# First stage of a three-part layer: rotations in groups of sixteen heads, two separate waits for their results, and an exchange issued one unit sooner

### What is the reference?

```python
# h: (16, 128, 1024); x: (16, 128, 64, 2) complex coefficients
def s4d(log_dt, C, B, inv_A_real, A_imag, L):          # H = 128, N = 64, L = 1024
    dt = exp(log_dt)
    Cc = C[..., 0] + 1j * C[..., 1]
    A = -exp(inv_A_real) + 1j * A_imag
    dtA = A * dt[:, None]
    Cc = (B[..., 0] + 1j * B[..., 1])[None] * Cc * (exp(dtA) - 1.0) / A
    V = exp(dtA[:, :, None] * arange(L))
    return 2.0 * einsum('chn,hnl->chl', Cc, V).real
h = s4d(log_dt, x, B, inv_A_real, A_imag, 1024)        # first stage
h = h + attention(layernorm(h), Wq, bq, Wk, bk, Wv, bv, Wo, bo)   # 32 heads of 32, causal
h = h + ffn(layernorm(h), gate, up, down)              # 2752 wide, quantized, with rank-32 terms
```

### What was edited?

Before unit 0 VectorE rotates only heads 0 to 15, with the coefficients copied to PSUM and the temporary in PSUM. For heads 16 to 63 GpSimd makes a1 in groups of sixteen heads (after units 1, 3 and 5) and VectorE a2 (at steps 0, 2 and 4). Heads 64 to 127 stay on GpSimd, later by two units. The waits for a1 and a2 are separate semaphores counted by group. GpSimd no longer waits for the second half's phases before unit 0. The first operation of the second half's phases (step times turn) goes from one instruction on VectorE to 32 on ScalarE; the last table of the second half is made in two quarters. The small product of mean and inverse deviation goes from ScalarE to VectorE, a Sqrt is executed once ahead of the units, the first mean is taken at the start of step 1, and the exchange of the maximum is issued after the store of unit 9 in place of unit 10.

```diff
--- before.py
+++ after.py
@@ -81,6 +81,7 @@
 TAB = 2 * TI + TJ
 STEPS_OF = [P * k for k in range(TI)] + [TJ * k for k in range(TI)] + list(range(TJ))
 HALF_H = H // 2
+LEAD_H = 2 * UH
 
 
 def ssm_and_norm(nc, ssm, cr, ci, h0_dram, xn_hi, xn_lo, ident, w_first, wv_first, b_first, first, rooms):
@@ -129,13 +130,17 @@
             phase_ps = [tables_only.enter_context(nc.psum_tensor(f"phase_ps{k}", [P, HALF_H, TAB], F32)) for k in two]
         ps = [st.enter_context(nc.psum_tensor(f"ssm_ps{s}", [P, UH // 2, P], F32)) for s in two]
         v_second = st.enter_context(nc.psum_tensor("v_second", [P, UH // 2 * P], F32))
-        cuts = st.enter_context(nc.psum_tensor("cuts", [P, 2, 2 * UH, TI], F32))
+        cuts_room = st.enter_context(nc.psum_tensor("cuts", [P, 4, UH * P // 8], F32))
+        cuts = cuts_room[:, 0:2, :].rearrange("p s (h k) -> p s h k", k=TI)
+        ab_ps = cuts_room[:, 2, :].rearrange("p (k h) -> p k h", k=2)
+        at_ps = cuts_room[:, 3, :].rearrange("p (h k) -> p h k", k=TI)
         pt = st.enter_context(nc.psum_tensor("n_pt", [P, KT, P], F32))
         pn = st.enter_context(nc.psum_tensor("n_pn", [P, KT, P], F32))
 
         s_in, s_c, s_const, s_dve, s_re, s_im, s_expm, s_square, s_pool, s_ab, s_turn = (
             sem("a_" + n) for n in ("in", "c", "const", "dve", "re", "im", "expm", "square", "pool", "ab", "turn"))
-        s_mag, s_phase, s_cos, s_trig, s_tab, s_a = (sem("a_" + n) for n in ("mag", "phase", "cos", "trig", "tab", "a"))
+        s_mag, s_phase, s_cos, s_trig, s_tab = (sem("a_" + n) for n in ("mag", "phase", "cos", "trig", "tab"))
+        s_taken, s_angle, s_a1, s_a2, s_ready = (sem("a_" + n) for n in ("taken", "angle", "a1", "a2", "ready"))
         s_v1, s_v, s_wp, s_wd, s_mm, s_tr, s_tok, s_mean, s_sq, s_std, s_rs, s_nrm, s_trn, s_hi, s_lo, s_cut, s_nrd = (
             sem("a_" + n) for n in ("v1", "v", "wp", "wd", "mm", "tr", "tok", "mean", "sq", "std", "rs", "nrm", "trn", "hi", "lo", "cut", "nrd"))
         s_out, s_ev = ([sem(f"a_{n}{s}") for s in two] for n in ("out", "ev"))
@@ -160,6 +165,13 @@
                 eng.wait_ge(s_nrd, u - by_dve[0] + 1)
             elif u >= 0:
                 eng.wait_ge(s_nrm, u + 1)
+
+        def ready(u):
+
+            return 1 + u * UH // LEAD_H if u < UNITS // 2 else HALF_H // LEAD_H + 1
+
+        def leads(g):
+            return slice(g * LEAD_H, (g + 1) * LEAD_H)
 
         def each(lag, k):
 
@@ -176,7 +188,7 @@
             for u in range(UNITS):
                 sp.wait_ge(s_tok, u + 1)
                 sp.dma_start(h0_dram[:, channels(u), :], tok[u % 2][:]).then_inc(s_out[u % 2], 16)
-                if u == UNITS - 6:
+                if u == UNITS - 7:
                     first.exchange(sp, 0)
             for s in two:
                 sp.wait_ge(s_out[s], 8 * UNITS)
@@ -240,40 +252,47 @@
             pool.wait_ge(s_ab, 4)
             pool.wait_ge(s_c, 32)
 
-            def rotations(part):
-
-                hs = heads(1)
-                e_re, e_im = tab1[:, hs, 0:TI], tab2[:, hs, 0:TI]
-                a_, b_ = bc(a[:, hs], TI, 2), bc(b[:, hs], TI, 2)
+            def first_rotation(hs, part):
+
                 if part == 0:
-                    pool.wait_ge(s_tab, 4)
-                    chain.mark(tt(a1[:, hs, :], a_, e_re, ALU.mult))
+                    chain.mark(tt(a1[:, hs, :], bc(a[:, hs], TI, 2), tab1[:, hs, 0:TI], ALU.mult))
                 if part == 1:
-                    chain.after(tt(at[:, hs, :], b_, e_im, ALU.mult))
+                    chain.after(tt(at[:, hs, :], bc(b[:, hs], TI, 2), tab2[:, hs, 0:TI], ALU.mult))
                 if part == 2:
-                    tt(a1[:, hs, :], a1[:, hs, :], at[:, hs, :], ALU.add).then_inc(s_a, 1)
-                if part == 3:
-                    pool.wait_ge(s_a, 3)
-                    chain.mark(tt(a2[:, hs, :], b_, e_re, ALU.mult))
-                if part == 4:
-                    chain.after(tt(at[:, hs, :], a_, e_im, ALU.mult))
-                if part == 5:
-                    tt(a2[:, hs, :], a2[:, hs, :], at[:, hs, :], ALU.subtract).then_inc(s_a, 1)
+                    tt(a1[:, hs, :], a1[:, hs, :], at[:, hs, :], ALU.add).then_inc(s_a1, 1)
+
+            def second_rotation(hs, part):
+
+                if part == 0:
+                    pool.wait_ge(s_a1, ready(UNITS - 1))
+                    chain.mark(tt(a2[:, hs, :], bc(b[:, hs], TI, 2), tab1[:, hs, 0:TI], ALU.mult))
+                if part == 1:
+                    chain.after(tt(at[:, hs, :], bc(a[:, hs], TI, 2), tab2[:, hs, 0:TI], ALU.mult))
+                if part == 2:
+                    tt(a2[:, hs, :], a2[:, hs, :], at[:, hs, :], ALU.subtract).then_inc(s_a2, 1)
 
             for u in range(UNITS):
                 s, ch, cut = u % 2, channels(u), channels(u, 0, CUT)
-                pool.wait_ge(s_tab, 2 if u < UNITS // 2 else 4)
-                pool.wait_ge(s_trig, 2)
+                pool.wait_ge(s_tab, 2 if u < UNITS // 2 else 5)
                 if u >= 2:
                     pool.wait_ge(s_mm, 2 * (u - 1))
                 nc.gpsimd.tensor_tensor(four(v[s], TJ), bc(tab1[:, ch, TI:2 * TI], TJ, 3), bc(tab1[:, ch, 2 * TI:TAB], TI, 2),
                                         ALU.mult).then_inc(s_v1, 1)
-                pool.wait_ge(s_a, 2 if u < UNITS // 2 else 4)
+                pool.wait_ge(s_a1, ready(u))
                 nc.gpsimd.tensor_tensor(four(w[s][0], C), bc(a1[:, ch, :], C, 3), bc(cre[:, ch, :], KT, 2), ALU.mult)
+                pool.wait_ge(s_a2, ready(u))
                 nc.gpsimd.tensor_tensor(four(w[s][1], C)[:, 0:CUT], bc(a2[:, cut, :], C, 3), bc(cim[:, cut, :], KT, 2),
                                         ALU.mult).then_inc(s_wp, 1)
-                if 1 <= u < 7:
-                    rotations(u - 1)
+                if u in (1, 3, 5):
+                    for part in range(3):
+                        first_rotation(leads((u + 1) // 2), part)
+                if 3 <= u < UNITS // 2:
+                    pool.wait_ge(s_tab, 5)
+                if 3 <= u < 6:
+                    first_rotation(heads(1), u - 3)
+                if u in (6, 7):
+                    for part in ((0,) if u == 6 else (1, 2)):
+                        second_rotation(heads(1), part)
 
             pool.wait_ge(s_v, UNITS)
             pool.wait_ge(first.s_scale_v, 1)
@@ -336,6 +355,11 @@
             for k, step in enumerate(STEPS_OF):
                 last = nc.scalar.activation(mag[:, :, k], t[2][:], ACT.Exp, scale=float(step))
             last.then_inc(s_mag, 1)
+            act.wait_ge(s_im, 1)
+            act.wait_ge(s_taken, 1)
+            for k, step in enumerate(STEPS_OF):
+                last = nc.scalar.activation(phase_ps[1][:, :, k], t[3][:, heads(1)], ACT.Copy, scale=float(step))
+            last.then_inc(s_angle, 1)
             act.wait_ge(s_const, 3 + 15)
             i, j1, j0 = slice(0, TI), slice(TI, 2 * TI), slice(2 * TI, TAB)
             quarter = half[5]
@@ -351,6 +375,9 @@
                 act.wait_ge(s_cos, k + 1)
                 nc.scalar.activation(phase_ps[k][N:P, :, j0], tab2[N:P, hs, j0], ACT.Sin, scale=-TWO_PI, bias=quarter[N:P, :]).then_inc(s_trig, 1)
 
+            nc.scalar.activation(std[0][:], eps[:], ACT.Sqrt).then_inc(s_ready, 1)
+            act.wait_ge(s_ready, 1)
+
             def columns(u, part):
 
                 act.wait_ge(s_mm, 2 * u + part + 1)
@@ -370,7 +397,7 @@
 
             def squares(u):
                 act.wait_ge(s_mean, u + 1)
-                act.wait_ge(s_tab, 4)
+                act.wait_ge(s_tab, 5)
                 if u >= 2:
                     act.wait_ge(s_trn, u - 1)
                 nc.scalar.activation(nrm[u % 2], tok[u % 2][:], ACT.Square, bias=minus_mean[u % 2][:],
@@ -382,7 +409,6 @@
 
             def normalise(u):
                 act.wait_ge(s_rs, u + 1)
-                nc.scalar.activation(rs[u % 2][:, 1:2], minus_mean[u % 2][:], ACT.Copy, scale=rs[u % 2][:, 0:1]).then_inc(s_turn, 1)
                 act.wait_ge(s_turn, u + 1)
                 nc.scalar.activation(nrm[u % 2], tok[u % 2][:], ACT.Identity, scale=rs[u % 2][:, 0:1], bias=rs[u % 2][:, 1:2]).then_inc(s_nrm, 1)
 
@@ -449,7 +475,11 @@
 
             def phases(k):
                 hs, turn = heads(k), phase_ps[k]
-                chain.after(tt(turn[:], bc(turns[:, hs] if k == 0 else t[3][:, hs], TAB, 2), bc(steps[:], HALF_H, 1), ALU.mult))
+                if k == 0:
+                    tt(turn[:], bc(turns[:, hs], TAB, 2), bc(steps[:], HALF_H, 1), ALU.mult).then_inc(s_taken, 1)
+                    dve.wait_ge(s_taken, 1)
+                else:
+                    dve.wait_ge(s_angle, 1)
                 chain.after(ts(tab1[:, hs, :], turn[:], MAGIC, MAGIC, ALU.add, ALU.subtract))
                 chain.after(tt(turn[:], turn[:], tab1[:, hs, :], ALU.subtract))
                 chain.mark(ts(tab1[:, hs, pair].bitcast(I32), turn[:, :, pair].bitcast(I32), 0x7FFFFFFF, None, ALU.bitwise_and))
@@ -471,44 +501,45 @@
```

(67 more changed lines are left out.)

### Where does the old version spend its time?

One profiled execution on the slowest core, in us unless ns is written; L12 is line 12 of the kernel. 1 busy time (PEld: TensorE's weight loads), 2 busy tenths in 40 slices (PEclk: granted clock), 3 DMA queues, 4 the chain that ended last, 5 costly groups with the idle time before them and its releaser, 6 DMA issues.

```text
span 1878.2 us, 31695 instructions
## 1 busy us (share of the span) xinstructions
PE 1779.6 (95%) x12772; PEld 970.3 (52%) x12772; DVE 1310.0 (70%) x1758; ACT 741.9 (40%) x1065; POOL 977.1 (52%) x683
## 2 busy tenths in 40 slices
PE   0897999999999999999999999999999999999999
PEld 0786565665666656545554344444444444444444
DVE  8885677777787887855656866775665555377775
ACT  4694334334433444422114544544444443112221
POOL 6881334434334344522360576675668776468672
PEclk9998999999999999999999999999999999999999
DMA  2232111210122221144432333343546453633531
GB/s 100 54 87 68 45 58 17 66 36 21 49 76 65 77 61 62 68 156 166 163 117 79 101 109 127 108 128 101 180 146 207 150 164 104 229 106 141 175 116 68
DMA packets 102705, 194.93 MB, mean 104 GB/s; under 512 B 14304, under 2 KB 75488, under 8 KB 92064
## 3 DMA queue, kind: packets, MB, share of 16 engines
q1 hardware_dynamic: 102560, 192.90, 32.1%
HBM read 135.72 MB, written 56.11 MB: 102 GB/s over the span
## 4 chain that ended last, share of the span: by engine, by line
PE 75%; DVE 10%; POOL 3%; issue 2%; ACT 2%; DMA 0%; DVEq 0%; ACTq 0%
PE acc L1572 13%; PE acc L1574 13%; PE acc L1740 9%; PE acc L1705 4%; PE ps_p L1364 4%; PE ps_p L1366 3%; PE ps_p L1365 3%; PE acc L1478 3%; PE acc L1480 3%; PE acc L1479 3%; PE ps_t L1391 3%; PE ps_p L1380 2%; PE ps_p L1381 2%; PE ps_p L1382 2%; PE ps_l L1581 2%
## 5 line engine op out<-in xcount | busy, mean ns | idle before, releaser
L1218 POOL TENSOR_TENSOR prob<-prob,mx 128x1024 f32<-128x1024 f32 x64 | 121.4, 1898 | 365.6 <-DVE mx L2169 365.6
L1364 PE MATMUL ps_p<-x_hi,w_qk 128*128 128x512 f16 x512 | 194.7, 380 | 0.0
L1365 PE MATMUL ps_p<-x_lo,w_qk 128*128 128x512 f16 x512 | 194.0, 379 | 0.0
L1366 PE MATMUL ps_p<-x_hi,w_qk 128*128 128x512 f16 x512 | 194.0, 379 | 0.0
L1271 POOL TENSOR_TENSOR hidden<-up,hidden 128x512 f16<-128x512 f32 x80 | 91.1, 1161 | 142.3 <-ACT hidden L1998 142.1
L1223 POOL TENSOR_TENSOR prob<-prob,sm 128x1024 f32<-128x1024 f32 x64 | 120.2, 1897 | 52.9 <-DVE sm L2176 52.9
L1380 PE MATMUL ps_p<-w_v,x_hi 128*128 128x256 f16 x512 | 140.4, 274 | 4.1 <-PEq L916 2.8
L1832 ACT ACTIVATE pth<-ps_t 128x512 f16<-128x512 f32 x128 | 76.1, 595 | 163.8 <-PE ps_t L1391 163.7
L1381 PE MATMUL ps_p<-w_v,x_hi 128*128 128x256 f16 x512 | 140.3, 274 | 0.0
L1382 PE MATMUL ps_p<-w_v,x_lo 128*128 128x256 f16 x512 | 140.3, 274 | 0.0
L2421 DVE SCALAR_TENSOR_TENSOR up<-acc,gu_scale,up 128x512 f32<-128x512 f32 x120 | 90.0, 750 | 61.5 <-PE acc L1574 61.0
(11 more groups left out here) (399 smaller groups left out, 4546.1 us busy)
## 6 DMA issues: line engine op xcount, KB each, us to landing
q_raw<-in_gu_q SPq DMA_DIRECT2D x42, 1024.0 KB, 6.2
hid_parts<-hidden_parts SPq DMA_DIRECT2D x16, 1376.0 KB, 7.0
hidden_parts<-hidden SPq DMA_DIRECT2D x42, 512.0 KB, 3.5
down_raw<-in_down_q SPq DMA_DIRECT2D x22, 512.0 KB, 3.6
w_raw<-in_w_qk SPq DMA_DIRECT2D x8, 1024.0 KB, 4.8
h_tokens<-n_tok SPq DMA_DIRECT2D x16, 512.0 KB, 3.7
o_parts<-ot SPq DMA_DIRECT2D x32, 256.0 KB, 2.3
wv_raw<-in_w_o SPq DMA_DIRECT2D x8, 1024.0 KB, 4.9
```

What stands on the lines that cost most here:

```text
L1218: nc.gpsimd.tensor_tensor(prob[s % 2][p][:], prob[s % 2][p][:], bc(mx[p][:], H, 2), ALU.subtract).then_inc(s_sub[p], 1)
L1364: nc.tensor.matmul(out[:], w[:, j % 2, m, 0, at], xn_hi[:, k, tok], start=(k == 0), stop=False)
L1365: nc.tensor.matmul(out[:], w[:, j % 2, m, 0, at], xn_lo[:, k, tok], start=False, stop=False)
L1366: last = nc.tensor.matmul(out[:], w[:, j % 2, m, 1, at], xn_hi[:, k, tok], start=False, stop=(k == KT - 1))
```

### What were the times without the change?

| | |
|---|---|
| median of 3 runs | 1879.42 us (1877.77 to 1879.56) |
| profiled execution, its own time | 1879.99 us |
| its span | 1878.2 us |
| TensorE busy over the span | 95% |
| VectorE, ScalarE, GpSimd busy over the span | 70%, 40%, 52% |
| 80 to 100 us: PE, DVE, ACT, POOL busy | 19.59, 16.86, 19.74, 19.92 of 20 us |
| 100 to 120 us: the same | 18.43, 18.56, 19.61, 15.34 of 20 us |
| 140 to 160 us: the same | 12.90, 13.68, 15.25, 7.29 of 20 us |
| granted clock, 60 to 80, 140 to 160 and 160 to 180 us | 0.91, 0.91, 0.74 |

### What did the forecast say?

The first stage, a chain through all engines paced by GpSimd at its start and ScalarE from unit 8, was taken as the bound. Gains of 4.2 + 1.4 + 3.3 = 8.9 us led to 1870.5 us, range 1865.5 to 1876 us.

### Did it help?

About level: a run takes 0.34% less time than it did.

| | before | after |
|---|---|---|
| median | 1878.89 us (8 runs, 1877.18 to 1881.60) | 1872.51 us (8 runs, 1871.39 to 1873.38) |
| profiled execution, its own time | 1879.99 us | 1872.55 us |
| its span | 1878.2 us | 1870.7 us |
| first value product of the layer (end of the first stage) | 167.19 us | 160.47 us |
| start of v of unit 0, 2, 8, 15 | 45.66, 62.45, 95.69, 136.99 us | 41.90, 52.93, 92.20, 133.90 us |

The ratio is 0.9966 (95% interval 0.9958 to 0.9975), 6.4 us less. The forecast was 1870.5 us, in a range of 1865.5 to 1876 us. The two traces put the gain in the first stage: it ends 6.7 us sooner, and behind it the spans differ by 0.8 us more.

A forecast was written before the change was run, and what follows sets the result against it.

The forecast's parts named there:

- the second term: Units 8 to 15, paced by ScalarE: the 283 ns product leaving ScalarE gives some 0.2 us in each of seven units, 1.4 us.
- The exchange: Late units: issued a unit sooner, the exchange ends VectorE's 2.20 us wait for the maximum; 3.3 us with refilling.
- The start: GpSimd drops waits of 1.52 and 1.96 us before unit 0 and 4.14 us between units 1 and 2.
- the first term: Up to unit 8: GpSimd's dropped waits, less 3.2 us for nine small operations, start unit 8 about 4.2 us sooner.
- Units 2 to 8: Nine new small operations on GpSimd cost an estimated 0.35 us each, 3.2 us, before unit 8.
- The other side: VectorE, given more work, paces units 0 to 8 and the late gain is lost at a lower clock: 1880 us.

### Why was the prediction right, and what was off in its sum?

The forecast was a sum of three terms, 8.9 us: 4.2 us by unit 8, 1.4 us from units 8 to 15, and 3.3 us at the exchange. Measured were 6.4 us in the median. In the same order the terms came to 3.5 us and to a loss of 0.4 us (starts of units 8 and 15 in the two traces), and to 3.2 us (the rise when the exchange alone was put back). The direction and the range held; the second term was wrong, and the first came near its size by errors that cancel, which was luck.

**The main cause of the gain is two things of about equal size.** The exchange issued one unit sooner gave 3.8 us when it was the only edit to the kernel before (1875.42 against 1879.2 us), and everything else without it gave 3.5 us (1875.74 us). The largest measured part of the rest is one that the forecast had not counted: taking the first operation of the second half's phases off VectorE, worth 2.2 to 2.3 us. The small product's move from ScalarE to VectorE cost about 1 us, which the times alone do not prove. By these differences some 2 us is left for the waits that GpSimd no longer makes, less their costs; that is an estimate (6.4 less 3.2 and 2.3, plus 1.0), and no run puts those waits back alone.

**The exchange.** The forecast of 3.3 us was near. It counted VectorE's 2.20 us of waiting and the refilling. The trace adds that TensorE ran slowly after the stall in the kernel before: the granted clock is 0.84 of full speed from 140 to 150 us, between its two levels (1.2 and 2.4 GHz), eight transposes take 1.67 us in place of 1.09 us and sixteen products 3.05 us in place of 1.95 us; with the exchange sooner the clock is 1.00 there. This loss does not come with every such stall. With the exchange put back on the changed kernel VectorE waited 2.59 us and the clock stayed at 1.00; the end of the stage moved by 2.3 us, where it moved by 4.3 us on the kernel before.

**The start: the mechanism was right, its size was not.** The forecast said that GpSimd would drop two waits ahead of unit 0, of 1.52 and 1.96 us, and one of 4.14 us ahead of its first rotation. It did. These waits are 7.6 us, and less the 3.2 us of small operations that leaves 4.4 us and not the 4.2 us that the forecast wrote. But unit 2 led by 9.5 us. To the 7.6 us come 2.2 us ahead of unit 0, 0.5 us of v of unit 0 (1.92 us in place of 2.38 us, which it took beside a rotation of VectorE with two SBUF inputs) and 1.1 us of a rotation that only moved behind unit 3; against them stand the first three small operations, 1.3 us, and 0.6 us of waiting for TensorE. The 2.2 us are a gain that the forecast had counted as zero. It said that moving 32 products of the second half's phases to ScalarE would cost nothing. It gained: v of unit 0 could start at 41.90 us, where GpSimd had been busy till 44.14 us. Before, one scaling on GpSimd ran beside a VectorE operation with two SBUF inputs; these are both engines' rows of the kernel before:

```profile
28.67 2.45 POOL L213 TENSOR_SCALAR ssm_t<-ssm_t 128x128 f32<-128x128 f32 x1
```

```profile
28.23 2.51 DVE L452 TENSOR_TENSOR phase_ps<-ssm_t,table_steps 128x2048 f32<-128x2048 f32 x1
```

GpSimd's row ends at 31.12 us, 0.4 us after VectorE's, and the same scaling takes 0.54 us after the change. With this one operation put back on VectorE the scaling took 2.45 us again, every unit started 1.8 us later and the kernel took 1874.83 us, 2.3 us more. Unit 8 then led the kernel before by 1.7 us only: without this gain the first term would have missed by 2.5 us. The Trainium skill, on its page "SBUF — State Buffer" (section "SBUF: two separate sides"), says that VectorE and GpSimd share a port pair by an exclusive lock: of a GpSimd operation that reads SBUF and a VectorE operation with two SBUF inputs, the one that starts first holds it for its whole length. The trace agrees: VectorE's row starts first, at 28.23 us, and GpSimd's takes 2.45 us against 0.54 us.

**Units 2 to 8: the loss was under-counted.** The nine small rotation operations took 3.8 us of GpSimd (0.40 to 0.46 us each), where 3.2 us had been estimated from a third of the 1.07 us row. And the last table, now made in two quarters on VectorE while GpSimd builds w, made GpSimd's 128x384 product 1.82 us long in place of 0.84 us, twice. That is 2 us, which the forecast did not see. Both times it ran beside a quarter table with two SBUF inputs, as in the conflict above; no run takes this pair apart. GpSimd also waited for TensorE, 0.60 and 0.55 us. The lead at unit 8 was 3.5 us, against a forecast of 4.2 us: 2.7 us won unforeseen, about 3.7 us lost unforeseen or extra. How much of the loss is GpSimd's own is open. With the small rotations moved to VectorE, GpSimd had 2.5 us less to do by unit 5 and that unit started no sooner (72.45 against 72.54 us), so the other engines set nearly the same pace.

**Units 8 to 15: this step failed.** The forecast took ScalarE for the pacemaker (it is busy 19.61 of 20 us from 100 to 120 us before) and gave 0.2 us a unit, 1.4 us in all, for the 283 ns product leaving it. The seven units took 41.30 us before and 41.70 us after. Two things stood against it.

- The product does not lie on the loop that sets the period. In the run with the product freed on VectorE this is one turn of it, 5.98 us long, each row starting as the one before ends or within 0.2 us of it: squares, deviation and high part on ScalarE, low part on VectorE, and then VectorE's own list up to the next mean, which releases the next squares. Rows are left out at the dots; on VectorE they fill the time from 108.57 to 110.71 us:

```profile
104.91 1.15 ACT L403 ACTIVATE magnitude<-n_tok,n_mean 128x1024 f32<-128x1024 f32 x1 [0.40 <-DVE n_mean L576]
...
106.19 0.29 ACT L408 ACTIVATE n_std<-n_square,n_eps 128x1 f32<-128x1 f32 x1
...
106.39 1.00 ACT L417 ACTIVATE x_hi<-n_pn 128x1024 f16<-128x1024 f32 x1
...
107.44 1.22 DVE L593 TENSOR_TENSOR x_lo<-n_pn,x_hi 128x1024 f16<-128x1024 f32 x1
...
109.40 0.67 DVE L780 TENSOR_REDUCE wv_quarters<-wv_raw 128x1 f32<-128x512 f32 x1
...
110.71 0.15 DVE L576 TENSOR_SCALAR n_mean<-n_total 128x1 f32<-128x1 f32 x1
110.78 0.81 DVE L554 TENSOR_TENSOR phase<-cuts,c_im 128x640 f32<-128x640 f32 x1
110.89 1.15 ACT L403 ACTIVATE n_nrm<-n_tok,n_mean 128x1024 f32<-128x1024 f32 x1 [0.39 <-DVE n_mean L576]
```

  Before, ScalarE did the product behind the high part, while VectorE was already at the low part (5.98 us a unit too).
- On VectorE the product stands ahead of the low part, that is on the loop, and as a product of two SBUF inputs it took 0.16 to 0.97 us although it writes one column. The longest one ends as GpSimd's row ends, at 83.46 and 83.45 us:

```profile
82.49 0.97 DVE L584 TENSOR_TENSOR n_rs<-n_mean,n_rs 128x1 f32<-128x1 f32 x1
```

```profile
81.51 1.94 POOL L282 TENSOR_TENSOR phase<-a,c_re 128x1024 f32<-128x1024 f32 x1
```

  With a form that has one tensor input it took 0.21 us each time, the stage ended 1.9 us sooner and the kernel took 1871.44 us; with the product back on ScalarE it took 1871.56 us. Both are about 1 us under the 1872.51 us of the whole change, so this part of the change cost a little rather than gave; by time alone the difference is within the intervals.

**The other side** that the forecast named (VectorE, with three second rotations and the small products added, sets the pace of units 0 to 8, and the late gain is lost at a lower clock) did not come to the 1880 us that it gave. A little of it is there. VectorE is busy 18.62 us from 60 to 80 us, where it was 15.00 us, and at the end of the stage the second-last group of eight transposes takes 1.94 us (clock 0.55 from 150 to 155 us) where the same group took 1.06 us before (clock 1.00 from 155 to 160 us), 0.9 us lost. And there was little room: with 2.6 us more of rotations on VectorE, and a wait added for it on GpSimd, the kernel took 1879.03 us, as much as before.

### What carries over to other kernels?

A busy share of 98% (19.61 of 20 us of ScalarE here) does not say that taking work from an engine shortens the period: follow one turn of the loop row by row, and see whether the operation stands between two of its rows or beside them. Look for one-column or small operations whose duration varies in the trace, and for rows that end together with a row of the other engine; that points to a conflict. Here it went away for the small product with one input given as a pointer scalar (one value for each partition, 213 to 216 ns each time), and the small rotations with one operand in PSUM took 284 to 290 ns each time. A stall late in a stage can cost more than its wait: in one of two kernels here TensorE came out of it at a lower clock.

### What did the hardware show that was not expected?

A VectorE product of two 128x1 columns in SBUF took 159 to 968 ns, median 415 ns, while GpSimd worked, and 213 to 216 ns as a product with a pointer scalar. In the other direction a GpSimd scaling of 128x128 took 2.45 us in place of 0.54 us. The two small transfers of the exchange, a write of one column to DRAM and its broadcast back, were issued 8.1 us apart (117.87 and 125.94 us in the changed kernel), though they move 0.5 and 64 KB; a token store of 512 KB had been issued on the same queue just before, and no run shows whether that store is the reason.
